# Nine buffers for the gathered expert rows beside the first half of the second attention, and the weighted sum of a tile in three instructions

**Trace summary.** The page is one execution under the profiler, slowest core; times in us unless marked ns, Lnnn a source line. Parts: engine busy times, 40 slices in busy tenths (PEclk is TensorE's granted clock), DMA queues, the critical chain, the costliest instruction groups (busy, mean ns, idle before and its releaser), DMA issues.

```text
span 2535.3 us, 42875 instructions
## 1 busy us (share of the span) xinstructions
PE 1636.0 (65%) x12518; PEld 1320.4 (52%) x12518; DVE 1567.5 (62%) x5537; ACT 882.6 (35%) x1837; POOL 1128.3 (45%) x1159
## 2 busy tenths in 40 slices
PE   3886888888886782377677757632665777677100
PEld 3564777777774561366566634421444566566100
DVE  5564455545445699477777756764777677677333
ACT  2673455455435461022122246512663222211000
POOL 1341000001012267777376443427770773665476
PEclk9896999999967995788788777775887888787555
DMA  9855877777705241599798754303333997998321
GB/s 341 206 123 87 140 141 133 125 125 129 122 1 136 77 133 58 162 318 305 251 306 279 237 115 88 65 19 90 109 106 88 296 327 244 292 288 269 98 60 56
DMA packets 363822, 414.73 MB, mean 164 GB/s; under 512 B 49668, under 2 KB 298440, under 8 KB 363592
## 3 DMA queue, kind: packets, MB, share of 16 engines
q1 hardware_dynamic: 281576, 323.85, 48.4%
q0 software_dynamic: 32768, 67.17, 8.9%
q10 hardware_dynamic: 49248, 20.99, 3.2%
HBM read 237.49 MB, written 174.33 MB: 162 GB/s over the span
## 4 chain that ended last, share of the span: by engine, by line
PE 38%; DVE 26%; POOL 12%; issue 11%; ACT 4%; DMA 4%; DVEq 2%; SPq 2%; ACTq 0%; POOLq 0%
POOL yr L1063 6%; POOL slots_in L1051 5%; PE bank L926 5%; PE bank L914 5%; DVE x L1000 4%; DVE junk L790 4%; PE bank L938 4%; PE bank L1115 4%; PE bank L1150 2%; PE bank L1143 2%; DVE yg L1037 2%; PE bank L1123 2%; DVE score L1020 2%; PE bank L1400 2%; DVEq L852 2%
## 5 line engine op out<-in xcount | busy, mean ns | idle before, releaser
L1063 POOL DMA_INDIRECT yr<-slots_out,row x512 | 485.1, 947 | 418.1 <-DVE x L1000 152.5
L1051 POOL DMA_INDIRECT slots_in<-xn_all,into x512 | 496.9, 971 | 279.2 <-issue 172.0
L914 PE MATMUL bank<-ident,xg 128*128 128x128 f32 x1152 | 197.8, 327 | 231.9 <-DVE half_T L1013 156.8
L914 PEld LDWEIGHTS bank<-ident,xg 128*128 128x128 f32 x1152 | 155.8, 167 | 255.6 <-issue 215.6
L1304 DVE SCALAR_TENSOR_TENSOR score<-score,causal 128x384 f32<-128x384 f32 x256 | 140.5, 589 | 237.6 <-ACT score L1206 237.5
L1037 DVE COPY yg<-bank 128x512 f32<-128x512 f32 x288 | 184.3, 682 | 155.2 <-PE bank L938 135.0
L1000 DVE SCALAR_TENSOR_TENSOR x<-yr,gate,x 128x128 f32<-128x128 f32 x512 | 180.1, 352 | 161.5 <-DMA yr<-slots_out,row 145.6
L961 ACT ACTIVATE half_T<-bank 128x512 f32<-128x512 f32 x144 | 86.0, 597 | 549.4 <-PE bank L914 383.8
L1294 POOL TENSOR_TENSOR qk_parts<-qk_rest,qk_parts 128x512 bf16<-128x512 f32 x32 | 36.3, 1157 | 428.2 <-ACT qk_parts L1236 428.2
L1115 PE MATMUL bank<-v,score 128*128 128x65 f32 x1536 | 205.0, 286 | 13.9 <-DVE y_tok L1322 8.0
L926 PE MATMUL bank<-half_T,score 128*64 128x128 f32 x2304 | 206.8, 337 | 0.0
(11 more groups left out here) (192 smaller groups left out, 3216.0 us busy)
## 6 DMA issues: line engine op xcount, KB each, us to landing
xg<-slots_in SPq DMA_DIRECT2D x144, 512.0 KB
slots_out<-yg SPq DMA_DIRECT2D x144, 512.0 KB
spread<-roots SPq DMA_DIRECT2D x32, 1024.0 KB, 8.8
slots_in<-fill SPq DMA_DIRECT2D x16, 1536.0 KB, 5.3
slots_in<-fill SPq DMA_DIRECT2D x6, 3072.0 KB, 26.7
wd<-in_moe_experts ACTq DMA_DIRECT2D x576, 32.0 KB
wd<-in_moe_experts SPq DMA_DIRECT2D x576, 32.0 KB
bounce<-qk_parts SPq DMA_DIRECT2D x32, 384.0 KB, 3.0
```

Of the source, the lines that this page charges most:

```text
L914: last = nc.tensor.transpose(bank[j // QUAD][:, (j % QUAD) * P:(j % QUAD + 1) * P], xg[:, G % 4, j * D:(j + 1) * D], ident[:])
L1051: nc.gpsimd.indirect_dma_start(slots_in, bass.IndirectOffsetOnAxis(into8[:, half, at:at + 1], 0), xn_all[:, own_tiles(r) + t, :], None).th ...
L1063: nc.gpsimd.indirect_dma_start(yr[:, R % 3, k, :], None, slots_out[half], bass.IndirectOffsetOnAxis(row8[:, half, at:at + 1], 0))\
```

**Timings so far.**

| what | value |
|---|---|
| median of 3 runs | 2544.02 us (2541.88 to 2545.52) |
| the profiled execution's own time | 2537.43 us |
| its span in the trace | 2535.3 us |
| granted TensorE clock, mean of the span | 0.801 |
| VectorE busy | 1567.5 us, 62% |
| TensorE busy | 1636.0 us, 65% |
| GpSimd busy | 1128.3 us, 45% |
| gathers of rows (L1063), GpSimd, 512 | 485.1 us busy, 947 ns each; idle before them 418.1 us, of which 152.5 us on VectorE's sums |
| sums (L1000), VectorE, 512 | 180.1 us busy, 352 ns each; idle before them 161.5 us, of which 145.6 us on the gathers |
| chain that ended last, by line | L1063 6%, L1000 4% of the span |

**Reference program.**

```python
probs = sigmoid(x @ router_w.T + expert_bias)
top_w, top_idx = top_k(probs, 8)                      # 8 of 160 experts for each token
top_w = 2.5 * top_w / (sum(top_w) + 1e-9)
h1 = silu(einsum('th,eih->eti', x, w_gate))           # 64 channels an expert
routed = einsum('eti,ehi->th', h1 * combine.T[:, :, None], w_down)
x = x + 0.5 * (routed + shared)
```

**Change tried.** Six more buffers (`yr_more`) lie in the memory of the attention's region. Round 1 uses nine buffers in turn, the other rounds three. A gather waits for the sum that used its buffer last. Beside the attention's first half run 12 of round 1's tiles, one and two in turn behind the eight batches, and four run behind the shared expert. In every round a tile's sum is one product of all 1024 gathered values with their gates, one reduction over the 8 rows into `ysum`, which reads the rows with a stride, and one addition to `x`, where eight instructions, each a product and an addition of 128 values, did it before.

```diff
--- before.py
+++ after.py
@@ -45,6 +45,7 @@
 FILL, FIRST_FILL, FIRST_FILLS = 3, 6, 6
 assert BATCH * FILL + FIRST_FILLS * FIRST_FILL >= HALVES * GROUPS
 SP_TILES = 4
+MORE_ROWS = 6
 
 H0, F0, E0 = 16, 16, 64
 G0 = P // F0
@@ -266,6 +267,7 @@
 
 
         yr = sb("yr", [P, 3, TOP, D])
+        ysum = sb("ysum", [P, 2, D])
         space, at = region()
         with space:
             qk_parts1 = at("qk_parts1", [P, 2, 3, SEQ], BF16)
@@ -283,6 +285,7 @@
             y1_T = at("y1_T", [P, 2, 2, SEQ])
             den1 = at("den1", [P, 2, H1])
             out1 = at("out1", [P, 2, P])
+            yr_more = at("yr_more", [P, MORE_ROWS, TOP, D])
         up_all = sb("up_all", [P, MOE1.pairs * P])
         xg = sb("xg", [P, 4, GROUP * D])
         wd = sb("wd", [P, 4, GROUP // 2, D])
@@ -310,7 +313,7 @@
         M1 = stage_sems("moe1", "normed turned tokens logits logit masked sigmoid ranked totalled placed rows "
                                 "table tabled tablein0 tablein1 scattered0 scattered1 sup shidden sdown sadded "
                                 "x0 x1 x2 x3 w0 w1 w2 w3 gturned gleft gright gup ghidden gdown gout stored0 stored1 stored2 "
-                                "fetched0 fetched1 fetched2 uploaded wup combined")
+                                "fetched0 fetched1 fetched2 fetched3 fetched4 fetched5 fetched6 fetched7 fetched8 uploaded wup combined")
         s_setup = sem("s_setup")
         SETUP = 4
         s_fill = sem("s_fill")
@@ -646,6 +649,19 @@
 
 
 
+
+
+
+        GATHERED, last_in = [], {}
+        for R in range(HALVES * TILES):
+            r, t = R // HALF_TILES, R % HALF_TILES
+            u = t % (MORE_ROWS + 3) if r == 1 else t % 3
+            uses, before = last_in.get(u, (0, None))
+            GATHERED.append((u, uses, before))
+            last_in[u] = (uses + 1, R)
+
+        def gathered_rows(u):
+            return yr[:, u] if u < 3 else yr_more[:, u - 3]
 
 
         def fill_slots(sp, first, count):
@@ -993,14 +1009,13 @@
             dve = c.eng
             R = r * HALF_TILES + t
             half = r % HALVES
-            dve.wait_ge(s[f"fetched{R % 3}"], 16 * TOP * (R // 3 + 1))
-            xt = x[:, own_tiles(r) + t, :]
-            for k in range(TOP):
-                at = t * TOP + k
-                ins = nc.vector.scalar_tensor_tensor(xt, yr[:, R % 3, k, :], gate8[:, half, at:at + 1], xt, ALU.mult, ALU.add)
-                if k < TOP - 1:
-                    c.link(ins)
-            ins.then_inc(s["combined"], 1)
+            u, uses, _ = GATHERED[R]
+            dve.wait_ge(s[f"fetched{u}"], 16 * TOP * (uses + 1))
+            xt, rows = x[:, own_tiles(r) + t, :], gathered_rows(u)
+            gates = gate8[:, half, t * TOP:(t + 1) * TOP].unsqueeze(2).broadcast_to([P, TOP, D])
+            c.link(nc.vector.tensor_tensor(rows, rows, gates, ALU.mult))
+            c.link(nc.vector.tensor_reduce(ysum[:, R % 2, :], rows.rearrange("p k d -> p d k"), AX, ALU.add))
+            nc.vector.tensor_tensor(xt, xt, ysum[:, R % 2, :], ALU.add).then_inc(s["combined"], 1)
             dve.wait_ge(s["combined"], R + 1)
             tile_stats(own_tiles(r) + t, 1)
 
@@ -1057,12 +1072,14 @@
                 pool.wait_ge(s[f"stored{k}"], 16 * (GROUPS // 3) * (r + 1))
             for t in range(HALF_TILES):
                 R = r * HALF_TILES + t
-                after(pool, s["combined"], R - 2)
+                u, _, before = GATHERED[R]
+                if before is not None:
+                    pool.wait_ge(s["combined"], before + 1)
                 for k in range(TOP):
                     at = t * TOP + k
-                    nc.gpsimd.indirect_dma_start(yr[:, R % 3, k, :], None, slots_out[half],
+                    nc.gpsimd.indirect_dma_start(gathered_rows(u)[:, k, :], None, slots_out[half],
                                                  bass.IndirectOffsetOnAxis(row8[:, half, at:at + 1], 0))\
-                        .then_inc(s[f"fetched{R % 3}"], 16)
+                        .then_inc(s[f"fetched{u}"], 16)
 
 
         def norm_tokens(dve, s, nb):
@@ -1818,11 +1835,11 @@
             gates1_sums(c, 1)
             groups_vector(c, M1, 1, lambda t: combine(c, M1, 0, t))
             ln_stats_vector(c, 6, 0, HALF_TILES)
-            attn1_vector(c, A1, 0, lambda k: combine(c, M1, 1, k))
+            attn1_vector(c, A1, 0, lambda k: [combine(c, M1, 1, t) for t in range(3 * k // 2, 3 * (k + 1) // 2)])
             ln_stats_vector(c, 7, 0, HALF_TILES)
             router1_vector(c, M1, 2)
             shared_vector(dve, M1, 2)
-            for t in range(HALF_TILES // 2, HALF_TILES):
+            for t in range(3 * HALF_TILES // 4, HALF_TILES):
                 combine(c, M1, 1, t)
             ln_stats_vector(c, 8, HALF_TILES, TILES)
             attn1_vector(c, A1, 1, lambda k: [gates1_tile(c, M1, 2, 2 * k + j) for j in range(2)])
```

**Forecast.** The prediction took GpSimd's gathers to bound the kernel behind round 2's shared expert. 46 us removed there, less 8 added in the attention, plus 0.3 gained at the last tile, made 38 us: 2506 us, range 2493 to 2520.

**After the run.** The kernel now needs 0.82% less time.

The changed kernel took 2516.07 us (2513.92 to 2525.21, 5 runs) beside 2543.95 us of the kernel before (2539.99 to 2545.52, 5 runs). The ratio is 0.9918, with a 95% interval of 0.9892 to 0.9945: 21 us faster, interval 14 to 27. The medians alone lie further apart, 27.9 us, and their quotient, 0.9890, falls just outside that interval, so the size of the gain is uncertain by several us.

The account below looks back on a forecast made before the run.

Parts of the forecast that it names:

- the price of a tile's sum: VectorE's sum of one tile: 2.7 us, or 3.0 us with statistics, against 3.29 us before.
- the term beside the groups: Sums beside the groups, where TensorE mostly leads, were to gain about nothing.
- The cause of the gain: GpSimd's gathers, stopped 46.50 us by three full buffers, would not stop with nine; sixteen tiles there at about 1631.
- The term of 46 us: Behind round 2's shared expert, four sums at VectorE's own pace take 12 us instead of 58.4 for eight: 46 us removed.
- strongest rival: Strided reduction four times slower, 4.9 us, a tile 6.7 us: 54 us added in the attention, 2570 us; slower overall 0.03.
- The attention: In its first half, twelve sums at 3.0 us less eight at 3.29, wholly on the path, part hidden: plus 8 us.
- The clock: TensorE, losing a pause of over 45 us, may be granted less in the stages behind; allowed for in the range.

**Why the prediction was wrong.**

The prediction said 38 us less, 2506 us, by three terms: 46 us off behind the shared expert, 8 added in the attention, nothing beside the groups. Measured were 21 us (ratio 0.9918, interval 14 to 27) and, in a second comparison, 14 us (0.9944). Counted from 2544 us these are 2523 and 2530 us, above the forecast range of 2493 to 2520; the first median by itself, 2516.07 us, lies inside it.

**The outcome has two main causes, of opposite sign.** The nine buffers gave 30 us, and the strided reduction took 15 to 21 us back: with the eight-instruction sums put back into the changed kernel the ratio was 0.9860 (0.9836 to 0.9884). Two steps of the prediction failed, and both concern the second cause: the price of a tile's sum, 3.0 us forecast and 3.69 measured, and the term beside the groups, about nothing forecast and 17.2 us measured in the traces.

**The cause of the gain was called rightly.** Before, GpSimd stood still for 112.4 us beside the attention and after it because its three buffers waited for sums, and eight sums behind the shared expert then took 58.4 us, most of them at the gathers' pace. After, it waits 0.3 us for sums there, and its last gather of this round starts at 1637.54, 65 us ahead of the first sum that follows the shared expert. Nine buffers alone, with the old sums and their old places, ran 30 us faster than the kernel before (ratio 0.9880, 0.9852 to 0.9908). This is more than the whole change brings. Four more tiles in the attention are worth another 5 us with eight-instruction sums, though the intervals of the two ratios overlap.

**The term of 46 us was nearly right.** Router, shared expert and sums took 63.1 us instead of 106.2, 43.1 less. Four tiles took 14.9 us, not 12.

**The pace of a sum was mis-sized.** A reduction of 1024 values was estimated at 1.2 us by doubling one of 512 neighbouring values of `bank`, which holds TensorE's results (0.69 us), and a tile with its statistics at 3.0 us. The reduction reads its eight values 512 bytes apart and takes 1.88 us, so that a tile takes 3.69, against 3.29 with eight instructions. The product (1.22 us) and the addition (0.29 for 0.25) were estimated well, though the row of 0.69 us that was taken for a product of 512 values is a subtraction. With the same 1024 values read as neighbours, in a kernel otherwise unchanged, which doesn't form the sum over the experts, the reduction took 1.22 us, a tile 3.04, and the time was 0.9815 (0.9788 to 0.9842) of the kernel before, 47 us less. So the prediction's own price for a tile would have given more than its 38 us. The prediction did name a slow strided reduction as its strongest rival, at four times the price and 2570 us, with a cost in the groups too; its sum had no such cost. Measured, the stride costs a factor of 1.54.

The Trainium skill's page SBUF — State Buffer, section Door 1: The DMA port swizzle, says that SBUF is read in lines of 16 bytes and that each step to a new line costs, with four values of 32 bits as the most that can be strided for free. The two durations agree with such a cost: at 512 bytes every value lies on another line, and the price is (1879 - 1220) / 1024, 0.64 ns a value. No run has a stride between 4 and 512 bytes, so where the cost begins isn't shown.

For an addition of two tensors of N values of 32 bits, the Trainium skill's page VectorE: DVE Perf Modes, section The TRN2 errata, has (N + 151) / 0.96 ns, which for the product of 1024 values would be an estimate of 1224 ns. The trace has 1222.

**That the sums beside the groups cost nothing was wrong too.** The prediction gave one clause for it, that TensorE mostly leads there, and no row. VectorE does sit idle there, some 2 us at a time. But TensorE waits in turn for VectorE's copy `half_T`, which stands behind the sum in VectorE's order, before it turns the tokens of a further group. The page of before already said so:

```profile
L914 PE MATMUL bank<-ident,xg 128*128 128x128 f32 x1152 | 197.8, 327 | 231.9 <-DVE half_T L1013 156.8
```

Both engines idle, and the sum lies on the loop all the same. Sixteen sums beside the groups of the last round went from 170.8 us to 179.1 with the strided form, were 168.8 with the eight instructions put back in the changed kernel, and 164.5 with neighbouring values. With the eight instructions put back for these 32 tiles alone, the kernel ran at 2504.14 us beside 2521.69 of the change on the same chip, 17.5 us for half of the 64 sums (16 by the ratios). By the durations alone it would be 32 times 0.4, 13 us; the rest comes along with a lower granted clock, below.

**The attention.** Predicted were 8 us more, and the traces show 10.5 (172.5 to 183.0). With eight-instruction sums and nine buffers, the four tiles moved there added 5.4 us (172.4 to 177.8), where four whole tiles at 3.29 us would be 13. The strided form adds another 5.2 (183.0). So the assumption that the sums there lie wholly on the path looks too dear, and the price of a tile was too cheap; that the term came out near 8 is luck. How much of the 13 us hides behind waits isn't shown: the granted clock of the stretch was 0.76 before, 0.75 with the nine buffers alone, 0.79 with the four tiles moved and 0.78 in the changed kernel, and TensorE's busy time there fell from 114.7 us to 107.2 between the second and the third.

**The clock.** A loss behind the removed pause is not shown. The granted clock of the span was 0.802 beside 0.801. In the attention's second half it was 0.77 beside 0.79, and the stretch 2.3 us longer; other kernels without the pause had 177.1 to 178.7 us there, beside 176.3. But the strided sum with three buffers, which keeps the pause, had 177.9.

**The sum in the profiled pair:** -43.1 behind the shared expert, +10.5 in the attention, +17.2 in the stretches with groups, +2.3 in the second half, +1.0 ahead of all this: -12 us. The measured ratios say -21 and -14; the traces place the split, not the last few us.

What stays open: the strided sum alone, with three buffers, was 27 us slower than the kernel before (ratio 1.0107, 1.0080 to 1.0133), while its trace shows 16, of which 14 lie beside the groups. Its attention was 2.8 us shorter, not longer, at a granted clock of 0.80 beside 0.76; why the clock differs there isn't known.

**What to carry to other kernels.**

When a producer stalls for buffers beside one stage and its consumer waits for it in the next, price the buffers by themselves: here they gave 30 us, and a rewrite of the consumer in the same change took 15 to 21 us back. Fewer instructions aren't less time when one of them changes the order in which memory is read; ask for a row with the same stride, not only the same count, before an estimate is doubled from it. And an engine that idles is not off the path: if the engine it waits for idles on it in turn, in the same loop, an added microsecond can count in full.

**What the runs showed of the hardware.**

- VectorE's reduction of 128 x 1024 values of 32 bits to 128 x 128 took 1220 ns over neighbouring values and 1879 ns over values 512 bytes apart.
- With strided sums, TensorE was granted 0.78 to 0.79 of its clock beside the last round's sums in three traces (the change, the change again, the strided sum alone), and 0.80 to 0.81 in the five others. Its busy time from the first to the last of these sums was 124.6 to 125.5 us against 120.1 to 122.3, for nearly the same count of matmuls. This makes up some 3 to 4 us of the 8 to 10 by which such a round grew. The lower level and the longer loop came together in this round. Beside the earlier sixteen sums the levels lie closer, 0.79 to 0.80 with the strided form and 0.80 to 0.81 without, and whether the clock or the loop came first was not tried.
- Four tiles' sums of 13 us, moved under the attention, made it 5.4 us longer. The granted clock of that stretch was 0.79 in the one trace and 0.75 in the other, so not all of the difference between 13 and 5.4 need be overlap.
